# Indirect transfers of a mixture-of-experts kernel issued in runs of three, each after the one in front has landed

## The diff under test

A run of scatters waits on GpSimd until the run in front has landed, and a piece of gathers until the piece in front has. The runs of scatters had the sizes 3, 3, 2 and 3, 3 already. The pieces of gathers were 2, 2, 2, 2 and 4, 2 tiles and are now 3, 3, 2 and 3, 3. VectorE adds pieces 0 and 1 after the first dense unit and one piece after each of the others, and the stores of the output follow these pieces.

```diff
     RUNS = [[3, 3, 2], [3, 3]]
-    PIECES = [(0, 0, 2), (0, 2, 4), (0, 4, 6), (0, 6, 8), (1, 8, 12), (1, 12, 14)]
+    PIECES = [(0, 0, 3), (0, 3, 6), (0, 6, 8), (1, 8, 11), (1, 11, 14)]
...
-            store(0, 2, out_ready, 2)
-            store(2, 2, out_ready, 4)
-            store(4, 2, out_ready, 5)
+            store(0, 3, out_ready, 2)
+            store(3, 1, out_ready, 3)
+            store(4, 1, out_ready, 4)
             store(B - 1, 1, y_taken, len(UNITS))
-            store(B - 2, 1, out_ready, 6)
+            store(5, 2, out_ready, 5)
...
-                if kind == "dense" and at < 2:
-                    finish(2 * at)
-                    finish(2 * at + 1)
+                if kind == "dense" and at == 0:
+                    finish(0)
+                    finish(1)
                 elif kind == "dense":
-                    finish(at + 2)
+                    finish(at + 1)
...
             def scatter(g, r):
+                if r >= 1:
+                    pool.wait_ge(scattered[g][r - 1], 16 * RUNS[g][r - 1])
...
             def gather(k):
                 g, first, last_tile = PIECES[k]
+                if k >= 1:
+                    pool.wait_ge(gathered[k - 1], 16 * (PIECES[k - 1][2] - PIECES[k - 1][1]))
                 pool.wait_ge(y_stored[g], 16 * len(group_units(g)))
```

## What the kernel has to compute

```python
# x: (8, 256, 128); cond_8: (8, 8)
c = cond_ref(x, cond_8, ...)          # shared MLP + top-2 of 8 expert MLPs for each batch, I = 512

h = layernorm(c) * gamma + beta       # over the 128 features
shared_out = silu(h @ q(shared_w1).T) @ q(shared_w2).T       # q: weights rounded to -1, 0, 1 times a scale
probs = softmax(h @ router_w.T); top_prob, top_idx = max(probs), argmax(probs)
h1 = silu(einsum('btd,efd->ebtf', h, q(expert_w1)))
eo = einsum('ebtf,edf->ebtd', h1, q(expert_w2))
routed_out = sum over e of eo[e] * onehot(top_idx)[e] * top_prob   # one expert for each token
out = x + shared_out + routed_out
```

## Baseline

| what | value |
|---|---|
| median of the runs | 194.04 us |
| profiled execution, its own time | 194.45 us |
| its span in the trace | 192.6 us |
| TensorE matmul busy | 166.9 us (87%) |
| VectorE busy | 138.5 us (72%) |
| ScalarE busy | 115.9 us (60%) |
| GpSimd busy | 92.0 us (48%) |
| indirect scatters (L1298) | 14, mean 1014 ns on GpSimd |
| indirect gathers (L1307) | 14, mean 988 ns on GpSimd |
| chain that ended last | PE 46%, DVE 16%, issue 10%, ACT 7%, another core or an unknown queue 5% |

### Profiler output for the unedited kernel

How to read it: one execution, slowest core, us unless ns; L and a number is a source line. 1 busy time by engine, 2 the same in 40 slices (tenths; PEclk the granted TensorE clock), 3 DMA queues, 4 the chain that set the end, 5 groups by cost and what they waited for, 6 DMA issues and landing times.

```text
span 192.6 us, 5009 instructions
## 1 busy us (share of the span) xinstructions
PE 166.9 (87%) x1633; PEld 149.5 (78%) x1633; DVE 138.5 (72%) x340; ACT 115.9 (60%) x290; POOL 92.0 (48%) x141
## 2 busy tenths in 40 slices
PE   7999699999999998999999877899839994599940
PEld 4779589999999996998997775698628893499830
DVE  0789999873699999999999994968632434363825
ACT  4547666766785775979565555969251750656410
POOL 5089500005999659756996871113710077101730
PEclk9999999999999999999999999999985999589998
DMA  5799198999100000000000113400137301122333
GB/s 166 241 336 295 39 295 225 316 324 331 25 17 15 17 10 7 18 9 10 7 17 7 44 41 117 119 0 17 43 119 199 95 27 54 56 70 82 96 100 109
DMA packets 26840, 19.83 MB, mean 103 GB/s; under 512 B 4728, under 2 KB 23552, under 8 KB 26816
## 3 DMA queue, kind: packets, MB, share of 16 engines
q1 hardware_dynamic: 25488, 17.12, 30.0%
q0 software_dynamic: 896, 1.84, 3.2%
q10 hardware_dynamic: 432, 0.56, 1.0%
HBM read 13.28 MB, written 5.64 MB: 98 GB/s over the span
## 4 chain that ended last, share of the span: by engine, by line
PE 46%; DVE 16%; issue 10%; ACT 7%; another core or an unknown queue 5%; POOL 2%; DVEq 0%; ACTq 0%; POOLq 0%
PE ps_gate L690 6%; PE ps_out L481 6%; DVE a L940 4%; ACT region L872 4%; PE ps_up L467 3%; PE ps_up L469 3%; PE ps_up L468 3%; PE ps_gate L468 3%; PE ps_gate L467 3%; PE ps_up L690 3%; PE ps_gate L469 3%; DVE a_sb L934 2%; DVE x_tok L1103 2%; PE ps_up L665 2%
## 5 line engine op out<-in xcount | busy, mean ns | idle before, releaser
L753 ACT ACTIVATE g_sb<-ps_gate 128x512 f32<-128x512 f32 x48 | 28.3, 590 | 22.2 <-PE ps_gate L469 15.7
L934 DVE SCALAR_TENSOR_TENSOR a_sb<-g_sb,mix_w,ps_up 128x512 f32<-128x512 f32 x32 | 23.8, 745 | 9.2 <-ACT g_sb L753 6.0
L1307 POOL DMA_INDIRECT routed<-routed_scratch,slot_u x14 | 13.8, 988 | 30.7 <-DMA routed_scratch<-w 27.1
L467 PE MATMUL ps_up<-x,w 128*128 128x256 f16 x96 | 26.2, 273 | 2.0 <-DVE a L934 1.7
L468 PE MATMUL ps_gate<-x,w 128*128 128x256 f16 x96 | 26.3, 274 | 1.1 <-issue 1.1
L467 PE MATMUL ps_gate<-x,w 128*128 128x256 f16 x96 | 26.3, 274 | 0.0
L469 PE MATMUL ps_gate<-x,w 128*128 128x256 f16 x96 | 26.3, 274 | 0.0
L468 PE MATMUL ps_up<-x,w 128*128 128x256 f16 x96 | 26.2, 273 | 0.0
L469 PE MATMUL ps_up<-x,w 128*128 128x256 f16 x96 | 26.2, 273 | 0.0
L500 PE MATMUL ps_out<-w,a 128*128 x128 | 23.5, 219 | 1.5 <-issue 0.9
L902 DVE SCALAR_TENSOR_TENSOR w<-region,w 128x512 f16<-128x512 f32 x23 | 20.1, 904 | 6.1 <-ACT w L735 4.7
(11 more groups left out here) (152 smaller groups left out, 403.3 us busy)
## 6 DMA issues: line engine op xcount, KB each, us to landing
region<-in_L_cond_skill_gate SPq DMA_DIRECT2D x8, 256.0 KB, 3.8
region<-in_L_cond_skill_up SPq DMA_DIRECT2D x8, 256.0 KB, 4.3
region<-in_L_cond_skill_down SPq DMA_DIRECT2D x8, 256.0 KB, 5.0
f_raw<-in_L_ffn_expert_w SPq DMA_DIRECT2D x1, 1024.0 KB, 9.0
routed_scratch<-w SPq DMA_DIRECT2D x4, 256.0 KB, 3.1
sorted_scratch<-zeros SPq DMA_DIRECT2D x1, 960.0 KB, 9.5
sorted_scratch<-zeros SPq DMA_DIRECT2D x1, 832.0 KB, 11.2
x_tok<-in_x SPq DMA_DIRECT2D x3, 256.0 KB, 6.5
```

Source lines behind the costliest of these rows:

```text
L467: pe.matmul(dst, w16[:, w_cols(e, 0, col)], x16[:, 0, xs], start=True, stop=False)
L753: act.activation(g_sb[:, Q % 2, :], ps_gate[Q % 2][:, :], ACT.Gelu_apprx_tanh, scale=1.0 / WS).then_inc(gelu_done, 1)
L934: dve.scalar_tensor_tensor(out=dst, in0=g_sb[:, Q % 2, :], scalar=weight, in1=ps_up[Q % 2][:, :], op0=ALU.mult, op1=ALU.mult).then_inc(pro ...
```

## Measured

The kernel now needs 3.2% less time.

The changed kernel took 191.65 us, the median of ten runs from 187.35 to 195.98; the kernel before took 194.48 us beside it. The ratio is 0.968, with a 95% interval from 0.961 to 0.976: faster, by about 6 us. That ratio counts only fast runs, which were the changed kernel's two quickest (187.35 and 189.45); the medians of all ten give 191.65 / 194.48 = 0.985, or 2.8 us.

The account below looks back on a forecast made before the run. The prediction took engines standing behind unbroken indirect transfers to hold 15.2 us of the last half; about 9 come back, 3.3 are paid for waits: 194 - 6 = 188 us, 8 times in 10 between 182 and 195.

Parts of the forecast that it names:

- released by no instruction of the program: Last half of the kernel: ScalarE, VectorE and TensorE stop within a few microseconds of one another while indirect transfers are in flight.
- The stands belong to the unbroken stream: Second group's scatters and both groups' gathers: engines stand during an unbroken stream of up to eight indirect transfers.
- a run of three would still starve the engines: Broken stream: three transfers keep the queue busy some 5 us, beyond the 4 us or so after which engines starved.
- In all 15.2 us hang on it: Last half: 3.85 us in second group's scatters, 5.55 in first group's gathers, 4.03 at the end, 1.8 of slow matmuls.
- the slow matmuls: After one stand, sixteen matmuls took 3.61 us instead of 1.79, counted as another 1.8 us.
- the hole at the end: End of the chain: a hole of 4.03 us, read as instruction fetches held up by the unbroken stream.
- The price of 3.3 us: Scatters and gathers: some 1.1 us for each new wait, about three of which can reach the path.
- 9 of 15.2 us back less 3.3: Whole kernel: fetches shortened, not freed, return about 9 us; new waits cost 3.3; 194 - 6 = 188 us.
- Held-up instruction fetches: Last half: engines stand because instruction fetches are held up by an unbroken stream of up to eight indirect transfers.

## Afterwards

### Why the prediction was right, and where its sum was not

The main cause: while the eight indirect gathers of the first group (tiles 0 to 7) ran without a break, TensorE's results came late and the engines that wait for them stood, ScalarE for 5.55 us; two waits for a landing in that stream freed them. With those two waits alone the kernel took 187.07 us where the one before took 192.98, a ratio of 0.967, close to the change's own 0.968, and all four of its runs (184.92 to 187.55) lay below all nineteen of the kernel before (191.01 to 194.88). The stretch in which those gathers run took 13.3 us in place of 19.7. With all gathers broken and the scatters not, it took 13.5 us: 4.3 us less idle time of TensorE, and 1.9 us less busy time, at a granted clock of 1.00 where it was 0.83.

The prediction read ScalarE, VectorE and TensorE as released by no instruction of the program. In the timelines of the kernel before, TensorE's wait was ended by ScalarE, so that ScalarE seems to be the late one:

```profile
157.48 0.61 PE L665 MATMUL ps_gate<-region 128*128 128x128 f16 x8
...
164.89 1.08 PE L665 MATMUL ps_gate<-region 128*128 128x128 f16 x8 [3.96 <-ACT region L872]
```

ScalarE's instruction at 163.49 us needs the eight matmuls of the first row, whose last is recorded as ending at 158.09. But the recorded ends of matmuls are modelled. The trace also holds the times at which semaphores changed, the counters by which one engine tells another that it is done: TensorE's counter for these matmuls changed at 163.38 only, 5.3 us after that end, and that for the sixteen matmuls recorded as ending at 160.93 at 166.48, just before VectorE went on at 166.50. ScalarE's and VectorE's own counters for their handed-on results changed within 0.01 us of the instruction's end (157.93 and 157.94, 162.04 and 162.05). With the two waits in the first group's gathers alone, no counter of TensorE was more than 1.3 us late in that stretch. Whether the matmuls themselves or only their signals were late is not shown.

**The stands belong to the unbroken stream: right.** With the new pieces and stores but no waits the kernel took 194.35 us against 194.03, and the stands were back. With six gathers in front of the only break it took 192.28 us against 192.98, with ScalarE standing 5.36 us: a run of six holds as one of eight does, and the stand ended in the break behind it. The reason given for getting only part of the time back, that a run of three would still starve the engines, did not hold for the gathers: with all gathers broken and the scatters not, no stand was left there.

**"In all 15.2 us hang on it": too much.** The sum counted 3.85 us of the second group's scatters and 1.8 us of the slow matmuls behind them, 5.55 us of the first group's gathers and 4.03 us of the hole at the end. Only the part of the first group's gathers came back. With the gathers alone broken it gave more than its term of 5.55, 6.1 us, because the clock behind the stand stayed up too; in the changed kernel's profiled execution it gave 4.4 us. The other 9.7 us were stands in front of something just as late:

- In the scatters the stand went and TensorE ran into the sorted rows, which now land later: it waited 3.44 us for them in the changed kernel. The slow matmuls moved behind this new wait (twelve in 2.56 us at a granted clock of 0.50, where they took 1.34 at 1.00 in the kernel before). With the waits in the scatters alone the kernel took 195.1 us against 194.03, ratio 0.997. This part of the change gained nothing.
- At the end the hole of 4.03 us went and VectorE waited 1.79 us for the last gather, which the break had pushed back. From the first dense unit to the end took 20.25 us before and 21.0 after. With the second group's gathers broken alone, the kernel took 193.03 us against 192.98.

**The price of 3.3 us: wrong in its place.** The prediction charged 1.1 us for each new wait and put three of them on the path. In the changed kernel a break cost 1.5 to 2.3 us in place of a gap of 0.30, so 1.2 to 2.0 more. In the first group's gathers it was free: the last of them was issued by 166.62 us and VectorE added the first piece at 175.39, long after. In the scatters and the last gathers the price was on the path and took the place of the stand that the break removed, so that neither kernel with those waits alone was faster or slower than the one before.

So the forecast of 188 us was near by luck, through errors that cancelled: 9 of 15.2 us back less 3.3, a net of 6, was a guess about three stretches, and the share that came back was not read from any row. Measured with the waits in the first group's gathers alone were 6 us in one stretch and about none in the others. The changed kernel's median of 191.65 us lies 3.65 above the forecast, and its profiled execution gained 4.4 us in that stretch, gained 0.7 in front of it and lost 0.8 behind it.

**Held-up instruction fetches: not borne out.** The prediction took the stands for instruction fetches that wait behind the stream. The DMA packets of the kernel before, from 150 to 165 us (queue, kind: packets, MB, share of 16 engines), hold no packet of the instruction queues, and ScalarE went on at 163.49 us, inside this window:

```profile
q0 software_dynamic: 224, 0.46, 10.7%
q1 hardware_dynamic: 731, 0.36, 8.7%
```

The next instruction packet came between 165 and 167 us:

```profile
q0 software_dynamic: 32, 0.07, 10.5%
q8 instruction: 1, 0.02, 3.7%
```

The Trainium skill, "Runtime: NRT & Kernel Launch", section "Instruction fetch mechanics", says that crossing from one 16 KiB block of instructions to the next costs an engine one step of a DMA queue, "mostly hidden"; this trace agrees so far as no packet of that kind lay in ScalarE's stand. None lay between 150 and 165 us in the kernel with waits in the scatters alone either, where TensorE's own matmuls crept. By the counters ScalarE waited for TensorE's late results, not for instructions. What in the stream makes TensorE late was not tried and stays open.

**The changed kernel is not the best of these.** Its profiled execution still had 2.43 us of the stand in the gathers, 15.30 us in that stretch. With the waits in the gathers alone there was none, the stretch took 13.53 us, and its four runs lay between 187.74 and 189.12 us, where ten of the changed kernel spread from 187.35 to 195.98. The two kernels differ in the waits of the scatters alone; that these bring the stand back, by moving the work against the gathers, is argued from the traces and not shown.

### What to carry to other kernels

When several engines stand at once and the trace names no releaser, look for what runs unbroken beside them; here a short wait that broke a stream of indirect transfers after every third paid, where nothing needed their result soon. Before a stand is counted as a gain, look at what the engine meets next: a stand in front of rows that land as late anyway is worth nothing. A change made of several waits is best tried one by one, since here two of them carried all of the gain.

### What was not expected

A stream of gathers slowed TensorE itself, in a stretch in which all transfers together kept the DMA engines busy for only 21%, at 56 to 58 GB/s. In the kernel with waits in the scatters alone, sixteen matmuls that take 1.95 us in the one with waits in the gathers alone were spread over more than 7 us, from 160.01 to 167.33 us, with gaps up to 0.82 us. And the granted clock followed: a mean of 0.83 in that stretch with unbroken gathers, 1.00 with broken ones. In the kernel before, TensorE was busy for 0.98 of the 5.20 us from 137.80 to 143.00, the stand in the scatters, at a granted clock of 1.00; the sixteen matmuls behind it, from 144.36, took 3.61 us at 0.50 (1.2 GHz), and sixteen later ones, from 152.85, took 1.79 at 1.00 (2.4 GHz).
